# A graph network on one core: node tiles also beside the last stage, no full wait between layers, other PSUM banks and another product order

**Profile.** The page is one execution under the profiler, slowest core; times in us unless marked ns, Lnnn a source line. Parts: engine busy times, 40 slices in busy tenths (PEclk is TensorE's granted clock), DMA queues, the critical chain, the costliest instruction groups (busy, mean ns, idle before and its releaser), DMA issues. The chain is left out here.

```text
span 2599.7 us, 55252 instructions
## 1 busy us (share of the span) xinstructions
PE 2180.5 (84%) x14133; PEld 1700.3 (65%) x14133; DVE 1928.1 (74%) x9366; ACT 1632.3 (63%) x3607; POOL 1523.0 (59%) x1577
## 2 busy tenths in 40 slices
PE   0699999999988888887899986999987999657772
PEld 0577777776777777775677764767655766547662
DVE  3466666667887787876898874998765999567773
ACT  0377777778666666666675555765555777336663
POOL 1777777740577777770367740467711655727776
PEclk9999999999999999998999999999999999668886
DMA  7367776664555555546468873569853655445552
GB/s 84 89 159 183 179 178 178 174 170 148 146 142 141 140 150 137 150 124 88 119 179 232 245 209 109 167 185 250 239 170 114 173 159 151 140 127 176 168 169 71
DMA packets 633556, 410.23 MB, mean 158 GB/s; under 512 B 155872, under 2 KB 563527, under 8 KB 633347
## 3 DMA queue, kind: packets, MB, share of 16 engines
q1 hardware_dynamic: 573373, 330.57, 46.1%
q0 software_dynamic: 50176, 75.81, 12.3%
q10 hardware_dynamic: 9798, 1.42, 0.5%
HBM read 213.77 MB, written 195.34 MB: 157 GB/s over the span
## 5 line engine op out<-in xcount | busy, mean ns | idle before, releaser
L987 POOL DMA_INDIRECT er<-u,gi x588 | 566.6, 964 | 558.9 <-DMA gi<-srcslot_d 302.9
L446 ACT ACTIVATE ob<-zb,fbias,ri 128x128 f32<-128x128 f32 x784 | 320.6, 481 | 14.6 <-DMA out_rows<-ob 14.6
L969 POOL DMA_INDIRECT er<-in_x,gi x196 | 187.3, 955 | 167.6 <-DMA gm<-in_xsrc_idx 104.9
L697 DVE SCALAR_TENSOR_TENSOR g1T<-bseg,g1T,bank 128x128 f32<-128x128 uint8 x567 | 196.8, 347 | 90.9 <-PE bank L1211 52.2
L949 POOL DMA_INDIRECT er<-in_x,gi x196 | 189.3, 966 | 116.8 <-issue 59.7
L1000 POOL DMA_INDIRECT out_rows<-e,gi x196 | 195.6, 998 | 103.9 <-issue 101.5
L499 DVE TENSOR_TENSOR zb<-bank,x 128x512 f32<-128x512 f32 x196 | 133.7, 682 | 136.7 <-PE bank L362 63.8
L952 POOL DMA_INDIRECT map_d<-slotv,gm x196 | 194.0, 990 | 59.7 <-issue 54.9
L362 PEld LDWEIGHTS bank<-ws_s,h2T 128*128 128x128 f32 x1568 | 217.6, 201 | 9.4
L971 POOL DMA_INDIRECT found<-map_d,gm x196 | 187.6, 957 | 60.5 <-issue 52.3
L538 DVE TENSOR_SCALAR x<-yb,mv,ri 128x128 f32<-128x128 f32 x784 | 222.6, 358 | 0.0
(11 more groups left out here) (239 smaller groups left out, 5573.8 us busy)
## 6 DMA issues: line engine op xcount, KB each, us to landing
xr<-in_x SPq DMA_DIRECT2D x196, 256.0 KB
u<-e SPq DMA_DIRECT2D x196, 256.0 KB
out_rows<-ob SPq DMA_DIRECT2D x196, 256.0 KB
hs_d<-er SPq DMA_DIRECT2D x147, 256.0 KB
u<-r SPq DMA_DIRECT2D x98, 256.0 KB, 3.7
hr<-hs_d SPq DMA_DIRECT2D x98, 256.0 KB, 3.5
bseg<-seg_d SPq DMA_DIRECT2D x147, 128.0 KB
msg_d<-mrow SPq DMA_DIRECT2D x49, 256.0 KB
```

The costliest lines, as they stand in the source:

```text
L446: op = nc.scalar.activation(ob[:, k, j, :], zb[:, u % 4, j, :], ACT.Identity, scale=ri[:, u % 4, 0, j:j + 1], bias=fbias[:, u % 4, j:j + 1])
L697: nc.vector.scalar_tensor_tensor(g1T[:, k, j * P:(j + 1) * P], segs[:, j, 1, :], before, ps[:, j * P:(j + 1) * P], ALU.mult, ALU.add).then ...
L987: gp.indirect_dma_start(er[:, k, j, 0:D], None, U[l], bass.IndirectOffsetOnAxis(gi[:, k, j:j + 1], 0)).then_inc(ag_in[k], 16)
```

**Old kernel.**

- median of 3 runs: 2605.31 us (2603.18 to 2605.79)
- profiled execution, its own time: 2601.5 us, span 2599.7 us
- TensorE clock, mean of the span: 0.949
- PE busy: 2180.5 us (84%)
- VectorE (DVE) busy: 1928.1 us (74%)
- ScalarE (ACT) busy: 1632.3 us (63%)
- GpSimd (POOL) busy: 1523.0 us (59%)

**Computes.**

```python
# x: 100000 x 128, 25000 edges sorted by dst
def _L0_gnn_ref(h, w, src, dst, W1, b1, W2):
    m = jnp.concatenate([h[src], w], axis=1)
    tmp = jax.nn.relu(m @ W1.T + b1)
    h_N = jax.ops.segment_sum(tmp, dst, num_segments=N_NODES)
    return jax.nn.relu(jnp.concatenate([h, h_N], axis=1) @ W2.T)

def _transformer_conv(x, src, dst, Wq, bq, Wk, bk, Wv, bv, Ws, bs):
    q, k, v, skip = x @ Wq + bq, x @ Wk + bk, x @ Wv + bv, x @ Ws + bs
    logits = jnp.sum(q[dst] * k[src], axis=-1) * (1.0 / jnp.sqrt(d))
    alpha = softmax of logits over the edges of each dst
    agg = jax.ops.segment_sum(alpha[:, None] * v[src], dst, num_segments=n)
    return agg + skip

x = _layernorm(x + _L0_gnn_ref(x, edge_attr_3, src, dst, ...))
h = x
for l in range(3):                       # relu between layers
    h = _transformer_conv(h, src, dst, Wq[l], ..., bs[l])
    if l < 2: h = relu(h)
out = _layernorm(x + h)
```

**Change tried.**

- Node tiles: 60 steps beside the sources, 61 beside the destinations, 14, 14 and 38 in the layers, and 23 in every second step of the last stage.
- Only the last layer ends with all engines waiting for everything; GpSimd and the DMA queue keep their wait at each layer. The border terms of a layer move into its first steps.
- Layers 0 and 1: aggregation alternates between banks 5 and 1, a tile's rows go through banks 6, 0 and 2 in turn; the transposes follow one step later and the skip product is issued one step earlier.
- Source stage: the second product of the skip path gives rows at once (bias by a small product), which drops four transposes and one copy.
- Last stage: final rows stay in hT and are scattered from there; the scatter's indices are loaded once; before each tile GpSimd reads two counts and waits until the node rows that it overwrites are stored.

```diff
 def iterations_end(last):
-    return UNROLL * -(-(NT + last + 1) // UNROLL)
+    return NT + last + 1
...
-SRC_LAST, DST_LAST, A_LAST, B_LAST = 7, 7, 4, 7
+SRC_LAST, DST_LAST, A_LAST, B_LAST = 6, 7, 4, 6
...
-LAYER_END = [NT + LAG + 3] * (LAYERS - 1) + [NT + 10]
-NODE_END = [LAG - 1] * (LAYERS - 1) + [NT + 10]
+LAYER_END = [NT + LAG + 4] * (LAYERS - 1) + [NT + 10]
+NODE_END = [10] * (LAYERS - 1) + [34]
...
+        def out_steps(step):
+            n = OUT_NODES
+            for i in range(-2, NT + B_LAST + 1):
+                on = [0 <= i - s < NT for s in range(-8, 20)]
+                if i % 2 or n >= DENSE_TILES + 10:
+                    step(i, i % UNROLL, lambda s: on[s + 8], (0, 0, lambda s: False))
+                else:
+                    seen = [0 <= n - s < DENSE_TILES for s in range(-8, 20)]
+                    step(i, i % UNROLL, lambda s: on[s + 8], (n, n % UNROLL, lambda s: seen[s + 8]))
+                    n += 1
+        def agg_bank(t):
+            return bank[5] if t % 2 == 0 else bank[1]
+        def row_bank(t):
+            return bank[(6, 0, 2)[t % 3]]
...
# GpSimd, last stage
-            def out_step(i, u, on, node):
-                if on(7):
...
-                    gp.wait_ge(bi_in[k], slot_count(0, t, k, 4))
-                    gp.wait_ge(edge_ready, count(NT, t))
-                    settle(gp)
-                    for j in range(J):
-                        gp.indirect_dma_start(out, bass.IndirectOffsetOnAxis(gi[:, k, j:j + 1], 0), e1[:, k2, j, :],
-                                              None, bounds_check=N_NODES - 1, oob_is_err=False).then_inc(s_fin[k2], 16)
-            pipeline(gp, out_step, B_LAST)
+            for t in range(NT):
+                gp.wait_ge(edge_ready, count(NT, t))
+                stored = [gp.value_load(need_i[0:1, k, t:t + 1], min_val=16, max_val=node_slots(2, k)) for k in range(2)]
+                for k in range(2):
+                    gp.wait_ge(o_out[k], stored[k])
+                settle(gp)
+                for j in range(J):
+                    gp.indirect_dma_start(out, bass.IndirectOffsetOnAxis(scat_all[:, t * J + j:t * J + j + 1], 0),
+                                          hT[:, t * T + j * P:t * T + (j + 1) * P], None, bounds_check=N_NODES - 1,
+                                          oob_is_err=False).then_inc(s_fin[t % 2], 16)
# TensorE, source stage
-                    nc.tensor.matmul(bank[4][:, :], ws_s[:, 1, :], g1T[:, k, :], start=True, stop=True).then_inc(s_e[6], 1)
-                if on(6):
...
-                        mm = nc.tensor.transpose(bank[5][:, j * P:(j + 1) * P], g2T[:, k, j * P:(j + 1) * P], ident[:, :])
-                    mm.then_inc(s_e[7], 1)
+                    nc.tensor.matmul(chunk_rows(bank[4][:, :]), parts[:, :], bias_rows(MID_AT, D, J), start=True, stop=False)
+                    for j in range(J):
+                        mm = nc.tensor.matmul(bank[4][:, j * P:(j + 1) * P], g1T[:, k, j * P:(j + 1) * P], ws_s[:, 1, :],
+                                              start=False, stop=j == J - 1)
+                    mm.then_inc(s_e[6], 1)
# TensorE, layers 0 and 1
                     if fused and on(LAG + 1):
                         t = i - LAG - 1
-                        if t:
-                            pe.wait_ge(b_rows, count(b0, t - 1))
-                        nc.tensor.matmul(bank[6][:, :], ws_s[:, l, :], hT[:, t * T:(t + 1) * T], start=True, stop=False)
                         pe.wait_ge(b_v[1], count(b0 * 4, t, 4))
-                        nc.tensor.matmul(bank[6][:, :], wv_s[:, l, :], g1T[:, t % 2, :], start=False, stop=True).then_inc(b_e[1], 1)
+                        nc.tensor.matmul(row_bank(t)[:, :], wv_s[:, l, :], g1T[:, t % 2, :], start=False, stop=True).then_inc(b_e[1], 1)
                     if fused and on(LAG):
...
-                        if t:
-                            pe.wait_ge(b_v[1], count(b0 * 4, t - 1, 4))
+                        if t >= 2:
+                            pe.wait_ge(b_v[1], count(b0 * 4, t - 2, 4))
...
-                            mm = nc.tensor.matmul(bank[5][:, j * P:(j + 1) * P], hr[:, t % 3, j, :], sel[:, t % 2, j, :],
+                            mm = nc.tensor.matmul(agg_bank(t)[:, j * P:(j + 1) * P], hr[:, t % 3, j, :], sel[:, t % 2, j, :],
                                                   start=True, stop=True)
                         mm.then_inc(b_e[0], 1)
-                    node_pe(pe, *node)
-                    if fused and on(LAG + 1):
-                        t = i - LAG - 1
+                    if fused and on(LAG + 2):
+                        t = i - LAG - 2
                         pe.wait_ge(relu_ready, count(b0, t))
                         for j in range(J):
-                            mm = nc.tensor.transpose(bank[6][:, j * P:(j + 1) * P], hT[:, t * T + j * P:t * T + (j + 1) * P],
+                            mm = nc.tensor.transpose(row_bank(t)[:, j * P:(j + 1) * P], hT[:, t * T + j * P:t * T + (j + 1) * P],
                                                      ident[:, :])
                         mm.then_inc(b_e[2], 1)
+                    if fused and on(LAG):
+                        t = i - LAG
+                        if t >= 3:
+                            pe.wait_ge(b_rows, count(b0, t - 3))
...
+                        nc.tensor.matmul(row_bank(t)[:, :], ws_s[:, l, :], hT[:, t * T:(t + 1) * T], start=True, stop=False)
...
+                    node_pe(pe, *node)
                 layer_steps(l, layer_step)
-                wait_all(pe, layer_end(l))
+            wait_all(pe, layer_end(LAYERS - 1))
```

More of the change, by code:

```diff
@@ L27 @@
 LAST_AT = SKIP_AT + LAYERS * D
-NBIAS = LAST_AT + D
+MID_AT = LAST_AT + D
+NBIAS = MID_AT + D
 ATTRS = 4
@@ L214, in gnn_program, with final_rows @@
         eT = hT[:, (NT - 2) * T:].rearrange("p (a n) -> p a n", a=2)
-        skipr, zr = xr, zb
+        skipr = hr
+        scat_all = logit_c.bitcast(I32)
+        dst_last = sb("dst_last", [1, NT], I32)
+        need = sb("need", [1, 2, NT])
+        need_i = sb("need_i", [1, 2, NT], I32)
+        def final_rows(t):
+            return hT[:, t * T:(t + 1) * T].rearrange("p (j f) -> p j f", j=J)
         minus = ob.rearrange("p a j f -> p (a j f)")[:, 0:800]
@@ L276, in pipeline @@
                 else:
-                    for k in range(i, i + UNROLL):
+                    for k in range(i, min(i + UNROLL, end)):
                         run(k, k)
@@ L863, in layer_step @@
                     node_load(sp, *node)
+                    if i == FIRST + 2:
+                        sp.wait_ge(s_fixd, 2 * (l + 1))
+                        for n in range(FIX):
+                            sp.dma_start(bass.AP(fix_d[l].tensor, n * NC * (D + 1), [[D + 1, HC], [HC * (D + 1), 2], [1, D + 1]]),
+                                         fixparts[:, n]).then_inc(s_fixout, 16)
+                    if i == 0:
+                        sp.wait_ge(s_fixout, 16 * FIX * (l + 1))
                     if on(-2):
@@ L897, in layer_step @@
                         sp.dma_start(bseg[:, t % 4], seg_rows(t)).then_inc(seg_in[t % 4], 16)
-                    if fused and on(LAG + 2):
-                        t = i - LAG - 2
+                    if fused and on(LAG + 3):
+                        t = i - LAG - 3
                         sp.wait_ge(b_rows, count(b0, t))
@@ L908, in out_step @@
                 b0 = l * NT
+                node_load(sp, *node)
                 if on(-1):
@@ L916, in out_step @@
                     sp.dma_start(bseg[:, k], seg_rows(t)).then_inc(seg_in[k], 16)
[L917 to L920, removed]
+                if on(-1) and i + 1 == 1:
+                    sp.dma_start(scat_all[:, :].rearrange("p (t j) -> p t j", j=J), scat_d.rearrange("t p j -> p t j")
+                                 ).then_inc(bi_in[0], 16)
+                if on(1):
+                    t, k = i - 1, (i - 1) % 3
+                    if t >= 3:
+                        sp.wait_ge(b_z, count(0, t - 3))
                     sp.dma_start(skipr[:, k], edge_rows(U[0], t)).then_inc(skip_in[k], 16)
-            pipeline(sp, out_step, B_LAST, flat=True)
+                node_store(sp, *node)
+            out_steps(out_step)
+            wait_all(sp, node_end)
             wait_all(sp, [(s_fin[k], in_slot(2, k, 1, 64)) for k in range(2)])
@@ L1145, in _ @@
                 b0 = l * NT
[L1147 to L1152, removed]
                 def layer_step(i, on, node, l=l, b0=b0):
                     fused = l < LAYERS - 1
+                    if i == FIRST + 1:
+                        pe.wait_ge(s_fixd, 2 * l + 1)
+                        for k in range(2):
+                            mm = nc.tensor.matmul(bank[3][0:HC, k * (D + 1):(k + 1) * (D + 1)], change[:, k * HC:(k + 1) * HC],
+                                                  a_s[:, l, :], start=True, stop=True)
+                        mm.then_inc(s_cols, 1)
+                    if i == 0:
```

(94 more changed lines are left out.)

92 lines of the change are left out of this document (37 added, 55 removed).

**Effect.** Change in run time: -2.2%.

| | before | after |
|---|---|---|
| median of 8 runs, us | 2605.44 (2601.6 to 2610.76) | 2547.06 (2542.96 to 2553.3) |
| ratio | | 0.9777, 95% interval 0.9765 to 0.9789 |
| span of the profiled execution, us | 2599.7 | 2547.0 |
| PE / VectorE / ScalarE / GpSimd busy, us | 2180.5 / 1928.1 / 1632.3 / 1523.0 | 2138.6 / 1922.6 / 1591.9 / 1523.5 |

The kernel became 58 us faster, where the forecast was 100 us, inside its range. The busy times fell by 2.5% at most and GpSimd's not at all, so what changed is mostly idle time, and GpSimd's is the one that tells. These are its six kinds of transfers in the page before, then after: the gathers of the layers (line 987, then 1035), the scatters of the last stage (1000, then 1049) and the gathers and writes of the first two stages. Their mean stays between 0.95 and 1.0 us; the idle time of GpSimd ahead of them stands behind the second bar.

What follows compares the result with a forecast made beforehand. It took VectorE and TensorE as limits beside node tiles, GpSimd without them, bank 6's serial chain after last gathers, and scatters in the last stage. Terms -40, -20, -66, -14, +5, +35 sum to -100: 2506 us, range 2450 to 2565.

Steps and rivals of the forecast that it cites:

- The source stage, forecast -20 us: Source stage: four transposes and a wide product give way to four small products and a bias, 1.2 to about 0.8 us.
- Seven node-only steps fewer beside sources and destinations, forecast -40: Source and destination stages: seven steps with only node work leave them, about 6 us each, -40 us.
- Layers 0 and 1, forecast -66: Layers 0 and 1: fewer node steps and shorter steps after the last gather, -33 us each, -66 together.
- The nodes' part: Layers 0 and 1: each loses five node steps over the gather's pace, 5 x 1.4 = 7 us.
- The tails' part: Layers 0 and 1: about 16 steps after the last gather fall from 5 to about 3.4 us each.
- Open borders, forecast -14: Layer borders: two of them opened, -14 us together.
- Layer 2 and the last stage, forecast +5 and +35: Layer 2: four more full node steps, +5 us; last stage: 23 node steps and two register loads per tile, +35 us.
- the case for slower: Last stage: loads and waits add 3 us per scattered tile, node steps full time; +250 us, near 2650; slower 0.03.
- Idle engines in the last stage: Last stage: scatters set the pace, VectorE and TensorE three quarters busy, so 23 node steps go into idle engine time.

**Why the prediction was right in its direction and too large.**

**The main cause.** GpSimd's indirect transfers set the pace: 1.27 to 1.30 us each in every stage that nothing else slows, 392 in the source stage in 509 us. Time was gained where GpSimd sat idle at the ends of stages. Behind the last gather of layers 0 and 1, TensorE had to wait 1.28 us a tile until ScalarE had copied the previous tile out of the one PSUM bank that both used. The new banks took that wait away: the steps there went from 4.78 to 3.61 us, and GpSimd's idle time from 82 to 67 us in each of the two layers. With one row bank, one aggregation bank and the old order put back, the kernel took 2576.33 us instead of 2547.06, so this part is worth 29 of the 58 us, the largest share; with the new banks but the old order it took 2546.53, so it is the banks. The node placement is worth 17 us net (2563.77 with the old one) and the dropped wait between layers 11 (2557.93 with it put back). The new products in the source stage are worth 2 at most (2549.04 with the old ones). The four add up to 59 us. Nothing is left for the last stage's new way of scattering: with the old node placement, layer 2 and the last stage took 619 us with it and 616 without.

**The source stage, forecast -20 us: the step that failed.** I priced TensorE's work there, 1.2 us against 0.8 us a tile, because TensorE was nearly full. But GpSimd issues eight transfers for each tile of that stage, 8 x 1.28 = 10.2 us, and 49 tiles make 502 us; the stage's transfers took 506 us before and 509 after, and 506 with the old products put back. With the old node placement and the new products the first destination gather came at 670.0 us, against 668.2 before. The page before the change had shown it: 59.7 us of the idle time ahead of the stage's 196 gathers (line 949) is "issue", in 188 pieces, the same 0.3 us behind each transfer that I had used for the layers and did not look for here.

**Seven node-only steps fewer beside sources and destinations, forecast -40: right.** With the placement alone undone, the two stages were 20.8 and 16.6 us longer, together 37.

**Layers 0 and 1, forecast -66: mechanism right, size off.** The nodes' part, 7 us a layer, was measured as 5.4 and 8.1. The tails' part, 26 us a layer from 16 steps going from 5 to 3.4 us, was mis-sized: the mean of these steps went from 4.73 to 3.72 us, and GpSimd's wait fell by 15.7 and 14.3 us. I had divided the whole idle stretch of 80 us by 16, though it also holds the last steps' stores and the start of the next layer, and I had taken ScalarE's 2.7 us of work a step as what bounds the new step. TensorE was busy for 58.2 of those 80 us, 3.6 us a step, which leaves less room; that this is what holds the new step at 3.61 us is read from busy times (55 of 60 us after) and no run tested it. The two idle times came back in full when the banks were undone.

**Open borders, forecast -14: right.** With the full wait between the layers put back alone, the kernel took 11 us more.

**Layer 2 and the last stage, forecast +5 and +35: right in sum, in part by luck.** The two took 38 us more than before. I expected scattered tiles to become slower by register loads on GpSimd and by fuller engines. The loads cost nothing that shows. The fuller engines did cost: beside node steps a tile's final rows became ready every 6.1 us over the first twenty tiles, against 4.1 us without node steps, and scatters, where they alone set the pace, need 5.3. This does not show in the scatters themselves, 261 us for 196 after and 258 before, because they started late. The wait for the first of them grew from 42 to 80 us. One half of that is rows that are ready later: 59.1 us behind layer 2's last gather instead of 41.0, with VectorE 91% busy by node steps and final rows. The other half, about 18 us, is the wait for stored node tiles, which asks for the first 180 of them ahead of any scatter. This second half cost little: by the 23rd tile the scatters had caught up with the rows, and where they started 12 us sooner, the kernel's span was 1.2 us shorter. So the price is about 18 us of later first rows and about 22 us of slower ones, less 3 us in layer 2's gathers.

The base of that forecast was misread as well. I took 1.54 us for a scatter before the change, from a group's busy and idle time; that idle time holds the 42 us ahead of the first scatter. The 196 scatters took 258 us, 1.31 us each. And the case for slower, +250 us to end near 2650, does not add up: +250 in place of +35 would have led to 2720.

**Idle engines in the last stage** were the forecast's picture of where room lay. They were filled, VectorE from 75% to 96%, and the work put there was not free: moved into layer 2 instead, so that about ten node steps still ran behind the last gather, it cost 9 us more, and left out there by the old placement it cost 17 us more in all, so that beside the last stage is the cheapest of the three places tried. The idle engine time behind layer 2's node tiles, about 80 us at a granted clock of 0.56, stayed unused; node steps that fill just that stretch were not tried.

**What to carry to other kernels.**

When one engine issues the same kind of operation through all stages, write down its first and last operation of each stage: the span is then its pace times its count plus the gaps, and a change can be priced gap by gap, while the fullest engine of a stage can mislead. Work moved into "idle" time is free only if it does not lie ahead of the operation that starts the pacing engine again, and if the steps beside which it runs stay shorter than that engine's own work for a tile (here 6.1 us against 5.3). Where the engine named as the end of a wait was done long before, here 20 us, look for another wait of the same instruction. A wait that repeats once a tile for the reader of the previous tile is a missing buffer: another bank removed it here, and reordering the products gave nothing on top.

**What the runs had not led me to expect.**

Two loads of a count into registers and two waits ahead of each scattered tile cost GpSimd next to nothing: the gap between two scatters stays at about 0.30 us across 45 of the 48 tile borders, as it does inside a tile. Only ahead of the first scatter do they show: with the old placement, where no store was waited for, it came 2.4 us after its rows were ready, against 1.0 before the change.

After TensorE's work had thinned out, in the steps of layer 2 behind its node tiles, its granted clock fell to 0.56 over 80 us, 59% busy at that. As GpSimd paced these steps, the slower clock had no price there that these runs show.
